# Constant products on TensorE where it would wait, in a two-layer transformer kernel on 8 cores

## What was changed

A bf16 tile of 128 x 512 is filled with ones by GpSimd, and TensorE multiplies its first 128 columns with all of it into a bank that nothing reads before it is written anew. The number of such products is fixed at each place: 36 before and 16 after the first product of the token load, 4 after each batch's transposes, 16 before the guarded iteration's column sum, 20 before the transposes of the norm ahead of latent attention, 18 before those of the norm in `output_and_route`, and 8 before the wait for the chosen tokens.

```diff
@@ -84,6 +84,11 @@
         self.sems.append(self.ctx.enter_context(self.nc.semaphore(name)))
         return self.sems[-1]
 
+    def keep_running(self, bank, times):
+
+        for _ in range(times):
+            self.nc.tensor.matmul(bank[:, :], self.ballast[:, 0:P], self.ballast[:, :], start=True, stop=True)
+
     def clear(self, sems):
 
         for sem in sems:
...
@@ -165,6 +170,7 @@
         @block.gpsimd
         def _(pool):
             g = nc.gpsimd
+            g.memset(p.ballast[:, :], 1.0).then_inc(S["ballast"], 1)
             g.memset(w["kbd"], 0.0)
             g.memset(w["vbd"], 0.0).then_inc(S["zeroed"], 1)
             pool.wait_ge(consts_loaded, 16 * len(p.consts))
@@ -186,8 +192,11 @@
 
         @block.tensor
         def _(pe):
+            pe.wait_ge(S["ballast"], 1)
+            p.keep_running(bank[VALUES], 36)
             pe.wait_ge(consts_loaded, 16 * len(p.consts))
             nc.tensor.matmul(bank[GATES][:, 0:E0], p.share[:, :], p.gateT[:, :], start=True, stop=True).then_inc(S["gate_summed"], 1)
+            p.keep_running(bank[VALUES], 16)
             tokens = lambda b, t: p.XT[:, b * T + t * P:b * T + (t + 1) * P]
 
             def gate_products(b):
@@ -206,6 +215,7 @@
                 for t in range(TT):
                     last = nc.tensor.transpose(bank[TURN[b % len(TURN)]][:, t * P:(t + 1) * P], x[:, t, :], p.ident[:, :])
                 last.then_inc(S["turned"], 1)
+                p.keep_running(bank[VALUES], 4)
             pe.wait_ge(p.weights_loaded, 16 * len(p.weights_a))
             quarter = lambda banks, j: bank[banks[j // 4]][:, j % 4 * P:j % 4 * P + P]
 
@@ -819,6 +829,8 @@
 
             for n in range(STEPS):
                 widen(n)
+                if plan and n == 1:
+                    p.keep_running(bank[Y], 16)
                 for i in range(plan.GUARDED if plan and n == 1 else 0):
                     plan.pe_total(pe, i)
                 for i in hooks.get(n - 1, ()):
@@ -833,6 +845,7 @@
                 narrow(n)
             for e in sum((es for n, es in mix_at.items() if n >= STEPS), []):
                 turn(e)
+            p.keep_running(bank[0], 20)
             pe.wait_ge(S["normed"], 1)
             for t in range(TT):
                 last = nc.tensor.transpose(bank[Y][:, t * P:(t + 1) * P], xn[:, t, :], p.ident[:, :])
@@ -1404,6 +1417,7 @@
             for t in range(TT):
                 last = nc.tensor.matmul(bank[1][:, t * P:(t + 1) * P], yc[:, t * P:(t + 1) * P], w["cprojT"][:, :], start=True, stop=True)
             last.then_inc(S["projected"], 1)
+            p.keep_running(bank[UP[0]], 18)
             pe.wait_ge(S["normed"], 1)
             for t in range(TT):
                 last = nc.tensor.transpose(bank[2][:, t * P:(t + 1) * P], p.x4[:, t, :], p.ident[:, :])
@@ -1513,6 +1527,7 @@
             for c in range(UP_EARLY, FC):
                 nc.tensor.matmul(bank[UP[c % 2]][:, :], w["up"][:, c * P:(c + 1) * P], p.x4T[:, :], start=True, stop=True).then_inc(S["upped"], 1)
             if by_sign:
+                p.keep_running(bank[SPREAD[0]], 8)
                 pe.wait_ge(S["chosen"], 1)
             for c in range(FC):
                 nc.tensor.matmul(bank[SPREAD[c]][:, :], p.expert_of[:, c, :], p.chosen_b[:, :], start=True, stop=True).then_inc(S["spread"], 1)
@@ -1763,6 +1778,7 @@
         p.latent_bias, p.wqk_bias = p.sb("latent_bias", [P, 4 * NG]), p.sb("wqk_bias", [P, 1])
         p.ident_b, p.causal_b = p.sb("ident_b", [P, P], BF16), p.sb("causal_b", [P, P], BF16)
+        p.ballast = p.sb("ballast", [P, T], BF16)
```

More of the change, by code:

```diff
@@ L135, in front @@
     S = {k: p.sem(f"front_{k}") for k in (
-        "gate_summed", "gate_ready", "masks", "var1", "guess1", "normed", "turned", "copied", "summed", "averaged", "own_low", "rooted", "zeroed", "projected", "placed", "wq_folded",
+        "ballast", "gate_summed", "gate_ready", "masks", "var1", "guess1", "normed", "turned", "copied", "summed", "averaged", "own_low", "rooted", "zeroed", "projected", "placed", "wq_folded",
         "qk_folded", "vo_folded", "qk", "voT", "vo_turned", "vo", "scored", "shifted", "exped", "inverted", "divided", "attn_turned", "attnT", "out",
```

## The computation

```python
x = x + L0_attn(layernorm(x))   # 16 heads of 64; keys and values are 8 chunk means of 64 tokens
x = x + L0_ffn(layernorm(x))    # 8 experts, width 512, silu(g) * u
x = x + L1_attn(layernorm(x))   # 16 heads of 8 into a latent of 32, rotary, causal
x = x + L1_ffn(layernorm(x))    # 16 experts of width 32, top 2; each expert takes its 256 best tokens

def L0_ffn(xf):
    la = -(xf @ gate_W.T) / 0.05
    for _ in range(20):          # Sinkhorn over all tokens of all batches
        la = la - logsumexp(la, axis=-1)
        la = la - logsumexp(la, axis=-2)
    pi = exp(la); top_idx = top_k(pi, 2)
    y = einsum(silu(xf @ W_gate) * (xf @ W_up), W_down)
    return sum_k y[top_idx[:, k]] * pi[:, k]

def L1_ffn(x):
    mask = one_hot(top_k(softmax(x @ wg + bg), 2)).sum(-2)
    route = scores * mask / (masked.sum(0) + eps)
    seq_ids = sort(top_k(route_e, 256))
    z = x + scatter_add(gelu(xg @ w1 + b1) @ w2 + b2)
    return layernorm(z) * gamma + beta
```

## The kernel as it stood

| | |
|---|---|
| time, median of 3 | 348.41 us (347.64 to 349.03) |
| profiled execution | 349.68 us; span of its slowest core 348.0 us |
| spans of the cores | 337.8 to 348.0 us |
| mean granted TensorE clock of the cores | 0.873 to 0.911 |
| TensorE busy (products) | 255.7 us (73%) |
| VectorE busy | 223.1 us (64%) |
| ScalarE busy | 127.6 us (37%) |
| GpSimd busy | 65.2 us (19%) |

### Its profile

How to read it: one execution, slowest core, us unless ns; L and a number is a source line. 1 busy time by engine, 2 the same in 40 slices (tenths; PEclk the granted TensorE clock), 3 DMA queues, 4 the chain that set the end, 5 groups by cost and what they waited for, 6 DMA issues and landing times. The chain is left out here.

```text
span 348.0 us, 3983 instructions; the slowest of 8 cores (337.8 to 348.0 us)
## 1 busy us (share of the span) xinstructions
PE 255.7 (73%) x1267; PEld 179.6 (52%) x1267; DVE 223.1 (64%) x616; ACT 127.6 (37%) x242; POOL 65.2 (19%) x73
## 2 busy tenths in 40 slices
PE   0055798999964788888799993857879998737860
PEld 0033798998753554545457661534545654324450
DVE  1587263699983998988968555475985570144731
ACT  1199036234511334344462322220124547613301
POOL 2000006246700660000000000075542001101000
PEclk9999998599996579999999998596995999985665
DMA  5898994000000000000000000066655000000001
GB/s 143 206 279 217 243 331 171 2 0 3 0 2 1 0 0 1 0 2 0 0 0 2 2 0 0 1 163 154 152 127 136 0 2 5 0 2 0 0 1 35
DMA packets 15545, 20.72 MB, mean 60 GB/s; under 512 B 3584, under 2 KB 9744, under 8 KB 15520
## 3 DMA queue, kind: packets, MB, share of 16 engines
q1 hardware_dynamic: 14160, 18.98, 20.5%
q10 hardware_dynamic: 1360, 1.45, 1.8%
HBM read 13.80 MB, written 0.26 MB: 40 GB/s over the span
## 5 line engine op out<-in xcount | busy, mean ns | idle before, releaser
L797 PE MATMUL bank<-XT_high,own_w_high 128*128 128x512 f32 x64 | 37.3, 582 | 3.2 <-PEq L152 3.2
L1317 DVE TENSOR_REDUCE own_la_latent_peak<-bank 128x1 f32<-128x512 f32 (+3 forms) x44 | 27.0, 638 | 13.7 <-PE bank L1164 13.4
L856 ACT ACTIVATE own_ffn_silu<-bank 128x512 f32<-128x512 f32 x32 | 18.7, 597 | 46.1 <-PE bank L797 46.0
L807 PE MATMUL bank<-own_ffn_product,own_w_raw 128*128 128x512 f32 x64 | 34.7, 630 | 0.2 <-ACT Z L850 0.2
L1276 ACT ACTIVATE own_la_prob<-bank 128x512 f32<-128x512 f32 (+1 forms) x44 | 23.2, 559 | 18.6 <-PE bank L1186 12.1
L917 DVE TENSOR_TENSOR own_ffn_product<-own_ffn_silu,bank 128x512 f32<-128x512 f32 x32 | 21.7, 681 | 11.4 <-DVE XB L904 5.7
L797 PE MATMUL bank<-XT_high,own_w_low 128*128 128x512 f32 x64 | 26.9, 421 | 0.0
L797 PE MATMUL bank<-XT_low,own_w_high 128*128 128x512 f32 x64 | 26.7, 417 | 0.0
L1161 PE MATMUL bank<-own_la_stack 96*128 96x512 f32 (+3 forms) x64 | 21.6, 411 | 6.7 <-DMA own_la_stack<-own_la_parts 4.9
L966 POOL TENSOR_TENSOR own_w_low<-own_w_raw,own_w_high 128x512 fp32r<-128x512 f32 x16 | 21.0, 1329 | 6.7 <-issue 6.7
L1186 PE MATMUL bank<-own_la_stack 98*128 98x512 f32 (+3 forms) x64 | 20.4, 406 | 1.8 <-issue 1.8
(11 more groups left out here) (319 smaller groups left out, 587.8 us busy)
## 6 DMA issues: line engine op xcount, KB each, us to landing
own_w_raw<-in_ffn_w SPq DMA_DIRECT2D x8, 768.0 KB, 16.0
own_la_stack<-own_la_parts SPq DMA_DIRECT2D x20, 128.0 KB, 2.6
own_la_stack<-Z SPq DMA_DIRECT2D x20, 128.0 KB, 2.4
X<-in_x SPq DMA_DIRECT2D x8, 256.0 KB, 6.9
w_wqT<-in_wqT SPq DMA_DIRECT2D x1, 512.0 KB, 7.6
w_wk<-in_wk SPq DMA_DIRECT2D x1, 512.0 KB, 7.6
w_wv<-in_wv SPq DMA_DIRECT2D x1, 512.0 KB, 8.4
w_wo<-in_wo SPq DMA_DIRECT2D x1, 512.0 KB, 8.8
```

Of the source, the lines that this page charges most:

```text
L797: last = nc.tensor.matmul(o[:, :], matrix[of_weight][:, e, c * P:(c + 1) * P], p.XT_parts[of_token][:, :], start=(i == 0), stop=(i == len( ...
L807: nc.tensor.matmul(bank[Y][:, :], down[:, e, c, :], product[n % RING][:, :], start=(c == 0), stop=(c == FC - 1)).then_inc(S["narrowed"], 1)
L856: a(silu[n % 2][:, :], bank[n % PAIRS_UP * 2][:, :], ACT.Silu).then_inc(S["silued"], 1)
L1317: v.tensor_reduce(peak[:, heads[0]:heads[0] + n, t], bank[banks[j % len(banks)]][:, 0:n * nk].rearrange("p (h k) -> p h k", h=n), AX, ALU. ...
```

## A guess before measuring

TensorE's low clock after idle waits was taken to cost time at five places; 3.5 + 1.5 + 2.5 + 1.4 + 2.5 = 11.4 us, less 1.5 for delays, gave about 10 us, 338.5 us, range 333 to 345.

## Measured

Run time went down by 2.9%.

The changed kernel took 341.35 us in the median of four runs (338.64 to 350.71), the kernel before 348.5 us; the ratio is 0.9708, with a 95% interval from 0.9669 to 0.9746. Two of the four runs, among them the one of 350.71 us, were disturbed by a lower clock on one die, which the ratio leaves out; the other two took 338.64 and 338.73 us. The profiled execution is that of 338.64 us. All eight cores became shorter: 330.5 to 336.9 us instead of 337.8 to 348.0.

What follows compares the result with a forecast made beforehand.

Steps and rivals of the forecast that it cites:

- The main cause: At five places TensorE idles and returns at its lower clock level; ballast fills those waits, for about 10 us in all.
- Token load: Products L214 and L223, 3.65 and 3.76 us, both halve on the path: 3.5 us return.
- Guarded iteration: After it TensorE is slow to about 125 us but VectorE is busy: of some 4 us only 1.5 return.
- Norm ahead of latent attention: After this layer norm TensorE is slow from 217 to 225 us and ends the waits: 2.5 us return.
- Last part: Transposes and L1413 give 1.4 us; L1524 and L1528 give 3.8 if the clock holds through the choice, counted as 2.5.
- Delays below 0.5 us each: Ballast about as long as the idle times it fills delays useful work little; 1.5 us subtracted in all.
- the bound of 0.26: One constant product costs at most 0.26 us, since four bf16 products took 1.03 us.
- The sum: Gains of 11.4 us over the five places, less 1.5 for delays: about 10 us, 338.5 us.
- The way to a slower kernel that was named: Clock falls in remaining or shifted gaps; ballast at 0.43 us each holds back transposes: 350.5 us; chance of slower 0.06.

## Afterwards

### Why the prediction was right in its total, and where its steps were off

The forecast was 338.5 us, 10 us less than before; the two fastest runs took 338.64 and 338.73 us, and the ratio 0.9708 of 348.5 us is 338.3. The main cause is the one that was named: after each wait TensorE came back at the lower of its two clock levels, and with constant products (the ballast) in the wait the dependent work behind it ran at the full one. The largest share came from the last part (output projection, routing, choice, last experts): 30.5 us before, 26.2 us after, 24.7 us with this ballast alone, which took the kernel from 348.92 to 343.18 us, and 30.15 us when only this ballast was left out, at 342.91 us. With 8 columns per product instead of 512, and TensorE idle for 4.29 us again, it was 30.4 us: it is the busy engine that counts and not the instructions.

The page "TensorE: Matmul & The Clock Gate" of the Trainium skill says in its section "What's actually happening" that the array's clock has two states, 1.2 GHz after idling and 2.4 GHz when it is busy. The trace agrees: the same 32 products of the last experts took 6.48 us where the granted clock read 0.50, and 3.84 us where it read 1.00.

Step by step, as the prediction had them:

- *Token load, 3.5 us from two sets of products that halve.* 1.7 us came. The first set, the key summaries, went from 3.65 to 1.97 us, and the way from its start to the start of the second from 5.3 to 3.6 us, on all eight cores. That the second, the folding of the query weights, would halve too was the step that failed: on the slowest core it took 3.75 us. TensorE still waited 1.74 us before the first set, behind the last ballast of the token load, and 1.64 us before the second, where the change puts none, and the clock fell. With 6 more products in each of these two gaps the second set took 2.02 us, and the way from the key summaries to the first scores 7.2 us. That way had gone from 12.15 to 10.45 us. It is the less certain figure, because its end scatters from core to core: three more kernels without ballast in the token load took 11.05, 11.25 and 11.45 us.
- *Guarded iteration, 1.5 us of some 4.* None came: the 32 steps of the first expert layer took 103.2 us before and after, and 102.95 us in the kernel without these 16 products. The prediction had the reason in hand, VectorE busy for 3.73 of 4 us, and should have followed it to zero. At the full clock TensorE just waits longer for VectorE, which was busy for 3.83 of 4 us. The products also missed the waits: on core 2 they were over at 106.1 us, TensorE then waited 1.55 and 3.12 us, and the clock fell all the same.
- *Norm ahead of latent attention, 2.5 us.* 2.05 us came, 19.45 to 17.4 from the norm's transposes to the first product of latent attention's stack; with this ballast alone 17.5.
- *Last part, 1.4 us for transposes and routing, and 2.5 us behind the choice, on the doubt that the clock might fall in the gaps that are left.* Transposes and routing gave 1.4 (1.8 to 1.3 and 7.0 to 6.1 us). The clock did fall in a gap that was left, the 3.25 us wait ahead of the choice, but it was back in time, and behind the choice 3.8 us came, all that had been put down for a clock that holds: from the chosen tokens' products to the last experts' 3.2 to 2.0 us, and from there to the first sum 5.9 to 3.2.
- *Delays below 0.5 us each.* One constant product costs 0.22 us at the full clock (20 took 4.48 us), less than the bound of 0.26. But the 18 in the output stage ran partly at the low level: they took 5.73 us on core 2, and on all eight cores the transposes started 0.7 us later (7.9 us behind the start of the part instead of 7.2). With the last part's ballast alone they met the full clock on seven cores, took 4.05 us and held nothing back. There the clock fell earlier, behind the routing, where the next transposes began 6.1 us behind the routing's products in either kernel, and not ahead of the choice: the four products there took 1.88 us instead of 3.41. The 1.5 us between 26.2 and 24.7 are these 0.7 us, 0.6 between the transposes and the chosen tokens' products (13.1 us against 12.5), and 0.2 from there to the last experts'.
- *The sum.* On the median core these parts give 1.7 + 0 + 2.05 + 4.3, about 8 us, delays already in it, and the median core's span fell by 8.5 us (341.35 to 332.85). The time, which is the slowest core's, fell by 10. The rest was in no term of the sum, so the total was met partly by luck. One piece of it shows in the profiles. In latent attention single cores go through a slow stretch. In the profiles of kernels with ballast ahead of the norm the 13 cores that had it took 65.6 to 65.9 us for that part, in those without it seven took 67.6 to 67.9 and one 65.5, against some 63 us for the other cores. The slowest core before was one with 67.8 and the slowest after one with 65.8, 2.1 us apart. What in the ballast makes that stretch cheaper was not tried and stays open. Two more pieces look like chance: on the slowest core the key summaries began at 35.5 us before and at 33.7 after, and the stretch from the first scores to the first expert layer took 57.1 us and 55.5, while over the cores of the kernel before these figures scatter from 32.7 to 37.1 and from 52.1 to 57.1.
- *No term for the end.* From the first sum to the end of the span the kernel before took 13.2 us, and all four kernels with ballast in the token load took about 0.4 us more. All other engines ended 9.8 us behind the first sum in every kernel; what grew is the last branch of TensorE's own instruction stream, 3.3 to 3.8 us before and 3.8 to 4.3 after. Why it grew stays open.

The way to a slower kernel that was named, a clock that falls all the same while slow ballast holds back the transposes, did occur in small: 0.7 us at the output stage, where the 18 products took 0.32 us each.

The windows of the slow stretch in latent attention (length; busy time of TensorE's products, of its weight loads, of VectorE, ScalarE and GpSimd; granted clock; DMA share; GB/s), first of the kernel before (core 7):

```profile
260.00:264.00 4.00, 4.00 (x14) 2.62 (x15) 1.38 (x2) 2.33 (x5) 0.00 (x0) 0.50 0.88 206
264.00:268.00 4.00, 4.00 (x17) 2.39 (x20) 2.78 (x5) 2.06 (x5) 0.69 (x2) 0.50 0.58 135
```

and of the changed kernel (core 2):

```profile
252.00:256.00 4.00, 2.20 (x13) 1.65 (x13) 2.90 (x6) 1.78 (x4) 1.27 (x1) 0.89 0.45 104
256.00:260.00 4.00, 3.97 (x17) 2.27 (x15) 2.61 (x4) 2.67 (x6) 0.65 (x1) 0.68 0.89 205
260.00:264.00 4.00, 3.99 (x29) 2.30 (x28) 2.43 (x6) 1.95 (x5) 1.87 (x2) 1.00 0.39 89
```

Before, the clock stays at the low level for all 8 us shown. In the changed kernel it is down only in the last part of the first window and the first part of the second, and reads 1.00 in the third.

### What to carry to other kernels

Filling TensorE's waits pays where dependent TensorE work stands right behind the wait (here the last part, 4.3 of some 8 us) and nothing where another engine is busy through the stretch (behind the guarded iteration, 0 us). Fill every wait of such a chain or the work behind one that is left may be slow again: in the token load two waits of 1.7 us kept 3.25 us away, more than the 1.7 us that came. Look where the wait really lies: 16 products that were over before the waits began did not keep the clock up in them. Size the ballast for the case that it starts at the low level, since products that outlast the wait delay the very work they are for, by 0.7 us here.

### What the runs showed of the hardware that was not expected

- The granted clock read 1.00 throughout the token load of the kernel before, yet the 16 products of the key summaries took 3.65 us, and 1.97 us once ballast ran ahead of them. Ahead of the first change of level in a trace, durations tell more than that column.
- At the same place of the same kernel the clock may fall on one core and hold on another. Without the guarded iteration's ballast the way from the output's first transposes to the norm's took 7.2 us on five cores and 7.9 us on three, and from the last experts' products to the first sum 4.8 us on three of the five and 3.2 us on the others.
- The transposes follow the clock like other products: four took 1.11 us at the low level and 0.60 to 0.66 us at the full one. The page "TensorE: Matmul & The Clock Gate" of the Trainium skill says in "Part 4: PE-mode transpose" that the full clock does not engage for transposes. These float32 transposes, with other products ahead of them, ran at both levels, and here the measurement decides.
